# An embedding tower on eight cores: the source of a subtraction, the order of loads and the place of layer 3 are changed

**Trace summary.** The page is one execution under the profiler, slowest core; times in us unless marked ns, Lnnn a source line. Parts: engine busy times, 40 slices in busy tenths (PEclk is TensorE's granted clock), DMA queues, the critical chain, the costliest instruction groups (busy, mean ns, idle before and its releaser), DMA issues.

```text
span 227.6 us, 3163 instructions; the slowest of 8 cores (207.9 to 227.6 us)
## 1 busy us (share of the span) xinstructions
PE 194.1 (85%) x1044; PEld 149.6 (66%) x1044; DVE 153.2 (67%) x459; ACT 73.4 (32%) x212; POOL 98.6 (43%) x89
## 2 busy tenths in 40 slices
PE   2978995604999996996199999999999999998996
PEld 2978972202338873875188778677776878777985
DVE  1051834999999987782459839975787987978000
ACT  4102836200000024355022256544226557650110
POOL 4720589992001234589325245342324536661000
PEclk9997987765788888888668888888888889999995
DMA  5974931640008900115600053000006000000000
GB/s 96 301 231 144 295 128 25 153 123 0 1 0 317 415 14 4 1 21 125 168 1 3 23 178 104 0 0 0 0 0 222 20 0 0 0 0 4 3 3 0
DMA packets 6448, 17.78 MB, mean 78 GB/s; under 512 B 1166, under 2 KB 3215, under 8 KB 5152
## 3 DMA queue, kind: packets, MB, share of 16 engines
q1 hardware_dynamic: 5408, 17.32, 24.3%
q0 software_dynamic: 1024, 0.26, 1.8%
HBM read 17.19 MB, written 0.39 MB: 77 GB/s over the span
## 4 chain that ended last, share of the span: by engine, by line
PE 46%; issue 23%; DVE 10%; DMA 7%; ACT 5%; POOL 3%; another core or an unknown queue 3%; SPq 2%; DVEq 0%; ACTq 0%
PE l_ps L588 9%; DVE sums_dve L454 7%; PE z_ps L610 7%; PE z_ps L603 6%; PE z_ps L614 6%; PE z_ps L611 6%; POOL emb L270 3%; DMA x0f<-x0f_dram 3%; PE z_ps L686 3%; DMA emb<-in_table,table_rows 3%; PE g_ps L634 2%; ACT w_high L497 2%; PE z_ps L660 2%; DVE prod L424 2%
## 5 line engine op out<-in xcount | busy, mean ns | idle before, releaser
L454 DVE SCALAR_TENSOR_TENSOR sums_dve<-z_ps,x0t,sums_dve 128x128 f32<-128x128 f32 x344 | 93.4, 340 | 22.8 <-PE z_ps L614 20.0
L531 ACT ACTIVATE scaled<-z_ps,x0t 128x128 f32<-128x128 f32 x152 | 43.5, 369 | 107.2 <-PE z_ps L614 103.8
L270 POOL DMA_INDIRECT emb<-in_table,table_rows x32 | 31.5, 985 | 54.0 <-DVE sums_dve L454 34.7
L610 PE MATMUL z_ps<-w_high,x_high 128*128 128x512 f32 x112 | 52.6, 469 | 0.0
L611 PE MATMUL z_ps<-w_low,x_high 128*128 128x512 f32 x112 | 47.6, 425 | 0.0
L614 PE MATMUL z_ps<-w_high,x_low 128*128 128x512 f32 x112 | 47.5, 425 | 0.0
L588 PE MATMUL l_ps<-prod,w 128*128 128x256 f32 x144 | 41.6, 444 | 6.9 <-DVE prod L424 6.8
L307 POOL TENSOR_TENSOR sums_pool<-sums_pool,scaled 128x512 f32<-128x512 f32 x24 | 30.8, 1283 | 37.1 <-ACT scaled L531 36.9
L588 PEld LDWEIGHTS l_ps<-prod,w 128*128 128x128 f32 x144 | 31.4, 223 | 15.4 <-issue 8.5
L603 PE MATMUL z_ps<-w,x 128*128 128x512 f32 x32 | 20.3, 807 | 13.8 <-DVE sums_dve L454 10.8
L424 DVE TENSOR_TENSOR prod<-x0h,x0f 128x512 f32<-128x512 f32 (+1 forms) x40 | 21.8, 595 | 11.5 <-DMA x0f<-x0f_dram 6.0
(11 more groups left out here) (61 smaller groups left out, 121.9 us busy)
## 6 DMA issues: line engine op xcount, KB each, us to landing
w<-in_w SPq DMA_DIRECT2D x8, 1024.0 KB, 7.1
x0f<-x0f_dram SPq DMA_DIRECT2D x6, 512.0 KB, 6.9
x0h<-x0h_dram SPq DMA_DIRECT2D x6, 256.0 KB, 7.7
w<-in_w_first SPq DMA_DIRECT2D x1, 1152.0 KB
prod<-in_w_second SPq DMA_DIRECT2D x1, 1024.0 KB
x0f<-in_wt SPq DMA_DIRECT2D x1, 768.0 KB
emb<-in_table,table_rows POOLq DMA_INDIRECT x32
x0h<-in_wt SPq DMA_DIRECT2D x1, 512.0 KB
```

Of the source, the lines that this page charges most:

```text
L270: nc.gpsimd.indirect_dma_start(out=emb[:, q, :], out_offset=None, in_=ins["table"], in_offset=bass.IndirectOffsetOnAxis(ap=table_rows[:, q ...
L454: nc.vector.scalar_tensor_tensor(total, quad_bank(n)[:, f * MAPS:(f + 1) * MAPS], scale_of(n, f), total if term >= first + 2 else bias1[:, ...
L531: made = nc.scalar.mul(scaled[:, at % SCALED, f * MAPS:(f + 1) * MAPS], quad_bank(n)[:, f * MAPS:(f + 1) * MAPS], scale_of(n, f))
L610: nc.tensor.matmul(quad_bank(n), high, quad_weights(w1_high, n), start=True, stop=False)
```

**Timings so far.**

| | before |
|---|---|
| time, median of 3 runs | 229.39 us (229.38 to 229.6) |
| profiled execution: its time / span of its slowest core | 229.36 / 227.6 us |
| spans of the eight cores | 207.9 to 227.6 us |
| granted TensorE clock of the eight cores | 0.816 to 0.926; 0.822 on the slowest core |
| busy on that core: TensorE, VectorE, ScalarE, GpSimd | 85%, 67%, 32%, 43% |
| chain that ended last | TensorE 46%, issue 23%, VectorE 10%, DMA 7%, ScalarE 5%, GpSimd 3% |

**Computes.**

```
e  = stack([tbl_f[ids[:, f]] for f in range(64)], axis=1)      # (512, 64, 16)
x  = e
for W, b in ((W0, b0), (W1, b1), (W2, b2)):                    # layers 1, 2, 3: 128 maps each
    z = einsum('bhd,bfd->bhfd', x, e).reshape(B, h * 64, 16)
    x = einsum('oc,bcd->bod', W, z) + b[None, :, None]
    outs.append(x.sum(axis=2))
h = concatenate(outs + [dense_ctx], axis=1)                    # 3 * 128 + 16
y = relu(relu(h @ W_top1 + b_top1) @ W_top2 + b_top2) @ W_top3
```

**Change tried.**

- x1's low part is computed from layer 1's PSUM bank plus the bias, less the high part, and no longer from x1 in SBUF.
- Two of the eight slices of the weights' low part are made by VectorE, six by GpSimd.
- Block 2's gathers are issued from quad 15 on, one a quad, and its x0 is stored and spread ahead of layer 3's weights.
- x0 has a column of ones as field 64, so the gram also holds x2's sum; the separate matmuls, their PSUM bank and copy are gone. The transposed x0 of later blocks and hidden layer 1 take space in layer 1's bank.
- The first half of the samples' layer 3, and two parts of hidden layer 1, stand among the last chunk's quads.
- ScalarE and GpSimd take 7 quads of a chunk instead of 6 (4 instead of 3 in the second chunk, 6 instead of 5 in the last); places of groups, copies and sums move with that.

```diff
-POOL_QUADS = [1, 3, 6, 8, 11, 13]
-POOL_QUADS_AT = {0: [], 1: [7, 10, 13], NCHUNKS - 1: [1, 3, 5, 7, 9]}
+POOL_QUADS = [1, 3, 5, 7, 9, 11, 13]
+POOL_QUADS_AT = {0: [], 1: [6, 9, 11, 13], NCHUNKS - 1: [1, 3, 5, 7, 9, 11]}
...
-L1_AT = [[16, 18, 20, 22, 24], [13, 16, 19, 22, 25], [8, 12, 16, 20, 24]]
-PRODUCT_AHEAD = 4
-X1_AFTER, X0T_AFTER = 2, 4
-FINISH_AT, GRAM_AT = 3, (6, 9)
+L1_AT = [[17, 19, 21, 23, 25], [8, 12, 16, 20, 24], [8, 12, 16, 20, 24]]
+PRODUCT_AHEAD = 3
+X1_AFTER, X0T_AFTER = 2, 5
+FINISH_AT, GRAM_AT = 4, (6, 9)
-RAW_PIECES, SPLIT_SLICES = 4, 8
+RAW_PIECES, SPLIT_SLICES, DVE_SLICES = 4, 8, 2
...
+L3_AMONG, HID1_AMONG = {5: (0, 4), 7: (4, 8), 9: (8, 12), 11: (12, 16)}, 14
...
-        t_ps = g_ps[:, 1, :]
-        sum2_ps, hid1_ps = z_ps[:, 3, 0:BATCH], z_ps[:, 4, 0:KH1 * BATCH]
+        t_ps = [g_ps[:, 1, 0:P]] + [l1_ps[:, COLS:COLS + P]] * (NBLOCKS - 1)
+        hid1_ps = l1_ps[:, P:P + KH1 * BATCH]
...
-            for n in range(SPLIT_SLICES):
+            for n in range(DVE_SLICES, SPLIT_SLICES):
                 weights_low(n)
-            ahead = {QUADS + 2 * q: (2, 2 * LOOKUPS + q) for q in range(LOOKUPS)}
+            ahead = {QUADS - 1 + q: (2, 2 * LOOKUPS + q) for q in range(LOOKUPS)}
...
-            sp.wait_ge(w_low_ready, SPLIT_SLICES)
+            store_x0(2)
+            spread_x0(2)
+            sp.wait_ge(w_low_by_dve, DVE_SLICES)
+            sp.wait_ge(w_low_ready, SPLIT_SLICES - DVE_SLICES)
             sp.wait_ge(quad_done, WHOLE_QUADS)
             for n in range(PIECES):
                 fields = slice(n * FIELDS // PIECES, (n + 1) * FIELDS // PIECES)
                 sp.dma_start(w2[:, fields, :], ins["w2"][:, fields, :]).then_inc(w2_in[n], 16)
-            store_x0(2)
-            spread_x0(2)
             store_x0(3)
             spread_x0(3)
...
-                nc.vector.tensor_tensor(x1_low[:, c % 2, :], x1[:, :], x1_high[:, c % 2, :].bitcast(F32), ALU.subtract).then_inc(x1_low_ready, 1)
+                nc.vector.scalar_tensor_tensor(x1_low[:, c % 2, :], l1_ps[:, 0:COLS], bias02[:, 0:1], x1_high[:, c % 2, :].bitcast(F32),
+                                               ALU.add, ALU.subtract).then_inc(x1_low_ready, 1)
                 nc.vector.tensor_reduce(sums[:, 0, samples(c)], x1[:, :].rearrange("p (b d) -> p b d", d=EMBED), AX.X, ALU.add).then_inc(sum1_done, 1)
...
             for g in GROUPS[:NGROUPS]:
                 product(g)
+            for n in range(DVE_SLICES):
+                dve.wait_ge(w_high_ready, n + 1)
+                nc.vector.tensor_tensor(weight_slice(w1_low, n), weight_slice(w1_raw, n), weight_slice(w1_high, n).bitcast(F32),
+                                        ALU.subtract).then_inc(w_low_by_dve, 1)
             low_x1(0)
...
                 if g.first and g.c:
-                    pe.wait_ge(x1_ready, g.c)
+                    pe.wait_ge(x0d_ready, g.c)
+                    pe.wait_ge(x1_low_ready, g.c)
...
                 if c:
-                    pe.wait_ge(gram_copied, 2 * (CHUNKS * c - 1))
+                    pe.wait_ge(x1_low_ready, c + 1)
...
+                if n >= NQUADS - QUADS and n % QUADS in L3_AMONG:
+                    pe.wait_ge(gram_copied, 2 * CHUNKS * (NBLOCKS // 2))
+                    pe.wait_ge(x0d_ready, NBLOCKS)
+                    layer3(0, *L3_AMONG[n % QUADS])
+                if n == NQUADS - QUADS + HID1_AMONG:
+                    pe.wait_ge(part3_ready, 1)
+                    pe.wait_ge(mlp_in, 16 * 5)
+                    pe.wait_ge(sum1_done, NBLOCKS)
+                    hidden1(0)
+                    hidden1(3)
                 quad(n)
 
             k = NCHUNKS - 1
-            pe.wait_ge(gram_copied, 2 * k)
-            pe.wait_ge(x0d_ready, NBLOCKS)
-            layer3(0, 0, 6)
             pe.wait_ge(scaled_ready, pool_quads(NQUADS))
-            pe.wait_ge(dve_summed, dve_terms(NQUADS - 3))
-            for e in range(k):
-                sum_x2(e)
             make_gram(k, (0, 1, 2, 3))
-            sum_x2(k).then_inc(sum2_filled, 1)
-            layer3(0, 6, L3_STEPS)
-            pe.wait_ge(mlp_in, 16 * 5)
-            pe.wait_ge(sum1_done, NBLOCKS)
-            hidden1(0)
-            hidden1(3)
             pe.wait_ge(gram_copied, 2 * k + 2)
             pe.wait_ge(gram_by_dve, 2)
             layer3(1, 0, L3_STEPS)
```

More of the change, by code:

```diff
@@ L28 @@
 CHUNK_SAMPLES = P // EMBED
+PAIR_COLS = 2 * (FIELDS + 1)
 BANK = 512
@@ L152, in dlrm_tower @@
         w1_raw = w2[:, :, :].rearrange("p f o -> p (f o)")
-        consts = sb("consts", [P, P + SET + 2 + 2 + KH2 + CHUNK_SAMPLES])
+        consts = sb("consts", [P, P + SET + 2 + 2 + KH2])
         ident, fold = consts[:, 0:P], consts[:, P:P + SET]
         pair_mask, bias02 = consts[:, P + SET:P + SET + 2], consts[:, P + SET + 2:P + SET + 4]
-        wt3 = consts[:, P + SET + 4:P + SET + 4 + KH2]
-        sample_mask = consts[:, P + SET + 4 + KH2:]
+        wt3 = consts[:, P + SET + 4:]
         bias1 = sb("bias1", [P, 2, MAPS])
@@ L167, in dlrm_tower @@
         x0t = sb("x0t", [P, 2, CHUNKS, FIELDS])
-        x0d = sb("x0d", [P, 2, CHUNKS, 2, FIELDS])
+        x0d = sb("x0d", [P, 2, CHUNKS, 2, FIELDS + 1])
         prod = sb("prod", [P, RING, GROUP_COLS])
@@ L178, in dlrm_tower @@
         x2t = sb("x2t", [P, NCHUNKS, MAPS])
-        gram = sb("gram", [P, FIELDS, BATCH])
+        gram = sb("gram", [P, FIELDS + 1, BATCH])
+        sums2 = gram[:, FIELDS, :]
         early = gram[:, :, :].rearrange("p f b -> p (f b)")
@@ L185, in dlrm_tower @@
         part3 = sb("part3", [P, NSETS, MAPS])
-        sums = sb("sums", [P, 3, BATCH])
+        sums = sb("sums", [P, 2, BATCH])
         hid1 = sb("hid1", [P, KH1 * BATCH])
@@ L201, in dlrm_tower @@
         x0_ps = [z_ps[:, n, :] for n in range(Z_BANKS)] + [g_ps[:, 0, :]]
-        t_ps = g_ps[:, 1, :]
-        sum2_ps, hid1_ps = z_ps[:, 3, 0:BATCH], z_ps[:, 4, 0:KH1 * BATCH]
+        t_ps = [g_ps[:, 1, 0:P]] + [l1_ps[:, COLS:COLS + P]] * (NBLOCKS - 1)
+        hid1_ps = l1_ps[:, P:P + KH1 * BATCH]
         l3_ps = [l1_ps[:, 0:MAPS], z_ps[:, 0, 0:MAPS]]
         sum3_ps, hid2_ps, y_ps = z_ps[:, 1, 0:BATCH], z_ps[:, 2, 0:KH2 * BATCH], z_ps[0:1, 3, 0:BATCH]
-        last_gram_ps = [g_ps[:, 0, 0:P], g_ps[:, 1, 0:P], z_ps[:, 1, 0:P], z_ps[:, 2, 0:P]]
+        last_gram_ps = [bank[:, 0:PAIR_COLS] for bank in (g_ps[:, 0, :], g_ps[:, 1, :], z_ps[:, 1, :], z_ps[:, 2, :])]
         ids_in, consts_in, bias1_in, rows_ready = sem("ids_in"), sem("consts_in"), sem("bias1_in"), sem("rows_ready")
@@ L219, in dlrm_tower @@
         sel_h_ready, sel_f_ready, x0_spread, x0_copied = sem("sel_h_ready"), sem("sel_f_ready"), sem("x0_spread"), sem("x0_copied")
+        ones_ready, w_low_by_dve = sem("ones_ready"), sem("w_low_by_dve")
         x0t_filled, x0t_ready, x0d_ready = sem("x0t_filled"), sem("x0t_ready"), sem("x0d_ready")
@@ L227, in dlrm_tower @@
         l3_filled, part3_ready, sum3_filled, sum3_done = sem("l3_filled"), sem("part3_ready"), sem("sum3_filled"), sem("sum3_done")
-        sum2_filled, sum2_done = sem("sum2_filled"), sem("sum2_done")
         mlp_filled, mlp_ready, bias_ready, out_written = sem("mlp_filled"), sem("mlp_ready"), sem("bias_ready"), sem("out_written")
@@ L391, in _ @@
             nc.vector.tensor_copy(sel_h.rearrange("p (n r) -> p n r", r=FT), ident.unsqueeze(2).to_broadcast([P, P, FT])).then_inc(sel_h_ready, 1)
+            nc.vector.tensor_copy(x0d[:, :, :, :, FIELDS].rearrange("p b s a -> p (b s) a"),
+                                  pair_mask.unsqueeze(1).to_broadcast([P, 2 * CHUNKS, 2])).then_inc(ones_ready, 1)
             dve.wait_ge(w0_in, 16 * 2)
@@ L484, in _ @@
             for r in (2, 3):
-                nc.vector.tensor_copy(gram_of(k)[:, r % 2, r // 2], last_gram_ps[r].rearrange("h (a f) -> h a f", f=FIELDS)).then_inc(gram_by_dve, 1)
+                nc.vector.tensor_copy(gram_of(k)[:, r % 2, r // 2], last_gram_ps[r].rearrange("h (a f) -> h a f", a=2)).then_inc(gram_by_dve, 1)
         @block.scalar
@@ L503, in turned_x0 @@
                     act.wait_ge(gram_ps_done, 2 * CHUNKS * (c - 1))
-                turned = t_ps[:, 0:P].rearrange("p (s f) -> p s f", f=FIELDS)
+                turned = t_ps[c].rearrange("p (s f) -> p s f", f=FIELDS)
                 nc.scalar.activation(x0t[:, c % 2, :, :], turned, ACT.Copy).then_inc(x0t_ready, 1)
                 for a in range(2):
-                    made = nc.scalar.mul(x0d[:, c % 2, :, a, :], turned, pair_mask[:, a:a + 1])
+                    made = nc.scalar.mul(x0d[:, c % 2, :, a, 0:FIELDS], turned, pair_mask[:, a:a + 1])
                 made.then_inc(x0d_ready, 1)
@@ L536, in store_gram @@
                 for b in range(2):
-                    nc.scalar.activation(gram_of(k)[:, b], g_ps[:, b, 0:2 * P].rearrange("h (u a f) -> h u a f", u=2, f=FIELDS),
+                    nc.scalar.activation(gram_of(k)[:, b], g_ps[:, b, 0:2 * PAIR_COLS].rearrange("h (u a f) -> h u a f", u=2, a=2),
```

(40 more changed lines are left out.)

**Predicted.** Three places were bounded by different waits, everything between by TensorE's own work. 229.4 less 12 (early), 7 (block 2's load) and 2 (last chain) gave 208.4; 1 us more at block boundaries made 207.5 us, range 202 to 214.

**After the run.** New time over old: 0.9686, so faster.

| | before | after |
|---|---|---|
| time, median of 4 runs each | 229.5 us | 222.46 us (221.59 to 223.22) |
| ratio, 95% interval | | 0.9686 (0.9638 to 0.9734) |
| profiled execution: its time / span of its slowest core | 229.36 / 227.6 us | 221.7 / 219.9 us |
| spans of the eight cores | 207.9 to 227.6 us | 216.8 to 219.9 us |
| granted clock, slowest core | 0.822 | 0.840 |

The kernel is 3.1% faster, 7 us and not the 22 us that were forecast. Two experiments have no interval, because most of their runs had one die slowed; their traces are used, and of their times the lowest.

What follows compares the result with a forecast made beforehand.

Steps and rivals of the forecast that it cites:

- the early hole: First chunk: VectorE's subtraction for x1's low part waits for GpSimd's slices, TensorE idles 10.78 us; removal brings quad 16 about 12 us earlier.
- the load of block 2: Block 2's rows are gathered late, stores wait behind layer 3's weights, TensorE 8 us idle; earlier gathers and spread save 7 us.
- the end: Last chain: 2.32 us of layer 3 and 2.07 us of hidden layer 1 move before the last gram, saving 2 us.
- the block boundaries: Idle time at the boundaries between blocks also leaves, counted as 1 us more.
- Everything between is TensorE's own work and stays: Stretches between the three changed places: bounded by TensorE's own work, so their time was taken as unchanged.
- the forecast's first two terms: 12 us from the first chunk's subtraction no longer waiting for GpSimd, and 7 us from block 2's rows landing earlier.
- The way to slower that was named: After 112 us: TensorE's clock falls from about 0.8 to 0.64, matmuls grow by 25 us, 232 us; slower had chance 0.03.
- The weaker rival: First chunk: the sum over x1, SBUF to SBUF, still stands behind GpSimd until 48, for 215 us; no separate chance given.

**Why the prediction was wrong.**

The forecast was 207.5 us (202 to 214) from 229.4: 12 us from the early hole, 7 us from the load of block 2, 2 us from the end, and 1 us more at the block boundaries. The measured 222.46 us is 7 us less than before.

**The main cause of the gain** is the low part's new source. Before, the subtraction had both operands in SBUF and, on four of eight cores, did not get through until GpSimd's eight slices were done: it lasted 15.7 to 18.9 us there and 0.42 or 0.43 us on the other four. The slowest core sets the time, so four cores were enough. With the source alone changed in the kernel before, the kernel took 210.09 us against 221.25 (ratio 0.948, 11.2 us): the 12 us of the forecast were about right. What the forecast didn't see is that half of the cores never had the hole, since it read one core only. Of the Trainium skill, "SBUF — State Buffer", section "Who interferes with whom", says that a VectorE instruction with two SBUF inputs contends with a GpSimd instruction that reads SBUF, and that one with at most one SBUF input, outside VectorE's 2-port modes, does not. The traces agree: 15.78 us against 0.48 us.

**The main cause of the shortfall** is one constant that the forecast passed over: x2 of a chunk, which TensorE needs for the gram at quad 6 of the next chunk, is finished by VectorE at quad 4 there and no longer at quad 3. Quad 3 is left to ScalarE and GpSimd, quad 4 is VectorE's own. So VectorE has to wait for quad 4, sum it and then finish, while TensorE has only quad 5 to do. TensorE stood 7.4 us for this on the profiled core, and after some of the waits its matmuls went 0.43 us apart instead of 0.26. With the constant put back to 3 in the whole change the kernel took 206.24 us against 218.39 on the same chip, 12.2 us less, and the waits fell from 11.4-12.3 us to 0.3 us or less. Put by itself into the kernel with the PSUM source alone, it took the ratio to the kernel before from 0.948 to 1.008, on two chips. The ratio 0.919 of the whole change with quad 3 would make 211 us of the first chip's 229.5, an estimate inside the forecast's range; no run on that chip shows it.

**The step that failed** is the sentence "Everything between is TensorE's own work and stays", and with it the 1 us to be won at the block boundaries. It took the stretch after 112 us, where TensorE had almost no idle time (0.6 of 64 us on a core without the hole), as unchanged, while the diff moved the places that kept it so. On the slowest core x1, layer 1's output, of block 2 came 22.3 us earlier than before, where the forecast's first two terms make 19; from there to the last x2 the kernel took 18.1 us more, for which the forecast had nothing (4.4 us of it is work that stood in the tail before). Two moves in it cost: the finish of x2, and the turn of x0, which now shares layer 1's bank and waits for the low part (3.4 us in three waits in all; no run took that away, so its worth in time is open).

**The 7 us for block 2's load and 2 us at the end** were of the right size together, as far as they can be told; singly they were not measured. With the late finish in both, the whole change took 218.39 us and the PSUM source alone 226.67 us on one chip: the rest is worth 8.3 us there. With the late finish in neither, the ratios are 0.9191 and 0.9479, 3% or 6 to 7 us (on two chips, so roughly). The forecast had 9 us. Between x1 of block 1 and of block 2 the lead over the kernel before grew by 4.2 us on the slowest core, with 2.7 us of the new waits for x2 in that stretch. At the end the tail is 3.5 us shorter than on that core, and with layer 3 put back behind the quads the stretch from x1 of block 3 to the end took some 3 us longer by the traces of two chips.

**The way to slower that was named**, a lower granted clock once the holes are gone, did not come on the core that sets the time: in the stretch after 112 us it was granted 0.78 after the change and 0.77 to 0.81 before, not 0.64. Two other cores, 6 and 7, had been granted 0.93 to 1.00 from 112 to 176 before and were granted 0.78 to 0.81 after; why is not shown. And with x2 finished at quad 3 the kernel, which has fewer waits, was granted more, 0.944 to 0.970 against 0.923 to 0.960 of the whole change on that chip. The falls to 0.50 in the traces stand behind idle time of TensorE, but 0.81 was granted without it: on a core of the kernel before TensorE was busy 32.83 of 33 us at 0.81. The weaker rival, the sum over x1 standing behind GpSimd, did not come either: with the PSUM source alone it took 0.41 us in the middle of GpSimd's slices.

**What to carry to other kernels.**

When a diff shifts places in a schedule that has no idle time, cost each shift by the engine that must finish first: what stands between the producer's last input and the consumer, and how much work the consumer has meanwhile. Look at all cores before a hole is taken for the kernel's: whether two engines meet can hang on less than a microsecond and differ from core to core, and the slowest core pays. In this kernel a VectorE operation beside GpSimd work was safe with one operand in PSUM: 0.48 us on every core.

**What the runs showed of the hardware.**

- VectorE, once behind GpSimd, did not get in between two of its instructions. The subtraction began at 37.31, in the second of eight slices of 2.3 us, and ended at 53.09, when the last was over at 52.81 (15.78 us in all). On another core its record starts 0.12 us ahead of GpSimd's first slice and still lasts 18.85 us. The Trainium skill, "SBUF — State Buffer", section "Who interferes with whom", says of VectorE's 2-port modes that the engine that issues first has the shared ports for the whole instruction and the other blocks; here, with two SBUF inputs, it was a whole run of instructions.
- The same shows in small: the addition of the two partial sums, both in SBUF, took 0.28 us alone and 0.95 us beside a GpSimd addition of 1.26 us. That is up to 0.67 of the 1.70 us for which TensorE stood there.
- Waits of 1.7 us could be followed by matmuls at 1.2 GHz for about 5 us (127.9 to 132.6 on core 1, granted 0.50 from 128 to 130), so a wait can cost more than its length. Other waits of that length were not followed by any: on core 4 of the same run two waits of 1.69 us, and the clock stayed at 0.81.
- Chips differ: the same kernel before took 229.5, 221.25 and 224.07 us on three, and the whole change, granted 0.84 on one and 0.92 to 0.96 on another, was only 2% faster there: the waits for x2 grew from 7.4 to 11.4 us and more.
